# Long two-operand operations of VectorE cut into pieces of 256 columns, in a graph transformer kernel

## The chip, the core and the metric

The kernel runs on one core of a Trainium2 chip. The metric is the time of one execution on the device in microseconds; three runs of the kernel before took 1823.44, 1827.87 and 1831.53 us. All arithmetic of note is in 32-bit floats. A time in the profile is counted from the start of its span.

## The reference

3125 nodes with 256 features, 50000 edges sorted by destination. After a layer norm of x (`xn`) two branches are added to x: a graph attention over the edges, and four layers of linear attention with a feed-forward part. A last feed-forward block with a selection of rows follows. Cut to what matters here:

```
# graph branch, 8 heads of 32
q = xn @ Wq + bq;  k = xn @ Wk + bk;  v = xn @ Wv + bv
logits = einsum('ehd,ehd->eh', q[dst], k[src]) / sqrt(32)
expv   = exp(logits - segment_max(logits, dst)[dst])
agg    = segment_sum(expv / denom[dst] * v[src], dst)
y      = layernorm(xn + gelu(agg + xn @ Wskip + bskip))

# mix branch, each of 4 layers
h = layernorm(x)
q = softmax(h @ Wq * s, axis=features);  k = softmax(h @ Wk * s, axis=nodes);  v = h @ Wv
x = x + (q @ (k.T @ v per head)) @ Wo + bo
x = x + gelu(layernorm(x) @ W1 + b1) @ W2 + b2
```

## The kernel before, in words

The 3125 nodes are 25 tiles of 125 rows, one row per partition; five tiles are a group. The 50000 edges are 400 per partition, taken five at a time: 80 batches. Each engine runs its own instruction stream in program order, and semaphores tie the streams. There is no scheduler: the order of the work is written out, and a table (`edge_table`) says at which tile of which stage of the mix layers a half of a batch's edge work stands.

The graph branch's tables (`q_tab`, and `kv_tab` with keys and values) are stored to memory first. Then the four mix layers run, and the edge work of the graph branch is interleaved with them. A layer has four stages:

- projection, called stage a: for each tile TensorE transposes and multiplies by the weights, ScalarE copies queries and keys with values out, and VectorE keeps a running maximum of the keys (L796). For each group of query tiles VectorE subtracts the row maxima (L780, L781), ScalarE takes the exponential, and VectorE divides by the sums (L786 to L788). In stage a that is done for three groups of five, in the feed-forward stage for the other two.
- keys: the maxima over all nodes are found, VectorE subtracts them from the keys in chunks of 2, 3, 5, 5, 5, 3 and 2 tiles (L828), ScalarE takes the exponential (L1205), TensorE sums keys by values (L1420).
- attention: ten tiles of the attention product ahead of the feed-forward part.
- feed-forward: 25 tiles of up and down products (L1346, L1355) with the other fifteen attention tiles (L1443) among them.

A batch of edges has two halves on VectorE. The first: wait for the gathered rows of queries and of keys with values, multiply them (L710, 1280 columns in place), reduce to logits (L716), two scans for the segment maxima (L722, L723), subtract (L725). ScalarE takes the exponential (L1121), and in its own stream it waits for those logits before it goes on to later tiles. The second half: multiply the carried row (L738, 264 columns) and the five rows of values (L741, 1320 columns) by the weights, five dependent multiply-adds (L754), and the sums are stored to a log. Layer 0's stage a has 8 halves, that of each other layer 11; the keys' stage has 2, the attention stage 3, the feed-forward stage 25 (24 in the last layer).

GpSimd issues the gathers: five for queries (L512) and five for keys with values (L519) per batch, each fetching one row per partition with row numbers that lie in SBUF. Batch b + 2 takes the buffers of batch b: its queries' gathers wait for L716 of batch b, its keys' and values' for L741. SyncE issues the stores and the loads of weights; the 2 MB of feed-forward weights of the next layer are requested when the last down product of a layer is done.

After the last layer a closing phase loads the last row of each node's run from the log, joins runs across partitions, and computes the last block.

Of the kernel before, what the change touches and what calls it, by code (L numbers as in the profile page):

```python
# [7 lines left out]
ALU = mybir.AluOpType  # L8
# [3 lines left out]
N, E, HID, HEADS, LAYERS, FF = 3125, 50000, 256, 8, 4, 1024  # L12
DH = HID // HEADS
P = 125
NT = N // P
G = 5
NG = NT // G
C = HID // 128
# [98 lines left out]
def gps_kernel(nc, A, out):  # L117
    ctx = ExitStack()
    with ctx:
# [462 lines left out]
        def _(v):  # L582
# [121 lines left out]
            def logits_first(b):  # L704


                k = b % 2
                v.wait_ge(e_q[k], GATHERED * (b // 2 + 1))
                v.wait_ge(e_kv[k], GATHERED * (b // 2 + 1))
                nc.vector.tensor_tensor(Q[:, k, :, :], Q[:, k, :, :], KV[:, k, :, 0:HID], ALU.mult).then_inc(e_prod, 1)  # L710

# [15 lines left out]
            def sums_first(b):  # L727
# [7 lines left out]
                if b:  # L735
# [4 lines left out]
                                                 w[:, :, 0:1].to_broadcast([P, HEADS, VW]), ALU.mult))  # L740
                nc.vector.tensor_tensor(S[:, k, :, 0:AW].rearrange("p t (h w) -> p t h w", h=HEADS),  # L741
                                        KV[:, k, :, HID:KVW].rearrange("p t (h w) -> p t h w", h=HEADS),
                                        w[:, :, 1:1 + T].rearrange("p h t -> p t h").unsqueeze(3).to_broadcast([P, T, HEADS, VW]),
                                        ALU.mult).then_inc(e_kv_used, 1)
                return n
# [31 lines left out]
            def shifted_queries(L, g):  # L777
                v.wait_ge(q_read, L * NT + g * G + G)
                rows = group(qe, g).rearrange("p j (h d) -> p (j h) d", d=DH)
                link(nc.vector.tensor_reduce(out=s40[:, :], in_=rows, axis=AX.X, op=ALU.max))  # L780
                nc.vector.tensor_tensor(rows, rows, s40[:, :].unsqueeze(2).to_broadcast([P, G * HEADS, DH]), ALU.subtract).then_inc(qsub, 1)  # L781

            def query_sums(L, g):
# [3 lines left out]
                link(nc.vector.reciprocal(qsum[:, :], qsum[:, :]))  # L787
                nc.vector.tensor_tensor(rows, rows, qsum[:, :].unsqueeze(2).to_broadcast([P, G * HEADS, DH]), ALU.mult).then_inc(q_norm, 1)  # L788

            v.wait_ge(gp_stored, TABLES_STORED)  # L790
            for L in range(LAYERS):
# [34 lines left out]
                for x, n in enumerate(CHUNKS):  # L826
                    rows = keys_of[:, i:i + n, :, :]
                    nc.vector.tensor_tensor(rows, rows, kmx_b.rearrange("p (c f) -> p c f", c=C).unsqueeze(1).to_broadcast([P, n, C, 128]),  # L828
                                            ALU.subtract).then_inc(kd, 1)
                    i += n  # L830
                    edges(EDGES["k", L, x])
# [718 lines left out]
```

## Time and profile before

| | |
|---|---|
| median of three runs | 1827.87 us (1823.44 to 1831.53) |
| the profiled execution | 1828.56 us, span 1826.5 us |
| VectorE busy | 1251.6 us (69%), 2790 instructions |
| TensorE busy | 1586.9 us (87%) |
| GpSimd busy | 1174.5 us (64%), 882 instructions |
| ScalarE busy | 1044.7 us (57%) |
| granted TensorE clock, mean | 0.937 of full speed |

Busy shares are means over stages with different limits. In the stretches of the layers the stages follow each other as: stage a of layer 0 from 129.5 us, its feed-forward stage from 280.4; layer 1 from 484.6, layer 2 from 845.9, layer 3 from 1192.0; the closing phase from 1565.6 us. The issue of a gather is GpSimd's own work and counts as busy; time in which the engine stands still inside such an instruction is counted as busy as well. Idle time of an engine that nothing waits for costs nothing.

### The profile page before, as it was taken

What the parts mean: (1) busy time and instruction counts of PE and PEld (TensorE: products, weight loads), DVE (VectorE), ACT (ScalarE), POOL (GpSimd) and SP (SyncE); (2) the same over time, 40 slices, a digit from 0 to 9 for tenths busy, and PEclk for the clock granted to TensorE, in tenths of its full rate; (3) what the DMA queues carried; (4) which work ended last, traced back from release to release, by engine and by line L of the source; (5) the groups of instructions that cost most, each with busy time, mean ns of one, the idle gap of its engine ahead of it and who ended that gap; (6) DMA issues with size and microseconds to landing.
All of it is one profiled execution on the core that took longest, in us unless ns stands there. A gap on an engine that the chain in (4) does not pass through costs nothing. (4 is left out here: it accounts for less than half of the span.)

```text
span 1826.5 us, 26244 instructions
## 1 busy us (share of the span) xinstructions
PE 1586.9 (87%) x8971; PEld 1300.4 (71%) x8971; DVE 1251.6 (69%) x2790; ACT 1044.7 (57%) x2782; POOL 1174.5 (64%) x882
## 2 busy tenths in 40 slices
PE   5989578999976799997956999978657999589999
PEld 3445368999744699995546999945557999478998
DVE  6337776877787678666976877679746865578623
ACT  2647436666664376665724776666336777259633
POOL 3418876878888768788887778888845877240000
PEclk9989888999997899998988999989878999799999
DMA  7666565556765655568557555685794555320002
GB/s 170 192 176 165 155 153 146 147 151 173 190 169 158 172 130 156 154 175 200 145 148 166 148 159 160 168 202 156 176 195 131 155 152 167 89 53 1 1 1 71
DMA packets 206237, 263.79 MB, mean 144 GB/s; under 512 B 119412, under 2 KB 151918, under 8 KB 206106
## 3 DMA queue, kind: packets, MB, share of 16 engines
q0 software_dynamic: 148128, 164.73, 36.7%
q1 hardware_dynamic: 56370, 95.84, 18.7%
q10 hardware_dynamic: 1608, 1.56, 0.3%
q8 instruction: 72, 1.18, 0.3%
q14 instruction: 59, 0.48, 0.1%
HBM read 190.42 MB, written 70.70 MB: 143 GB/s over the span
## 5 line engine op out<-in xcount | busy, mean ns | idle before, releaser
L519 POOL DMA_INDIRECT KV<-kv_tab,src_i x400 | 550.9, 1377 | 158.2 <-issue 120.0
L512 POOL DMA_INDIRECT QWB<-q_tab,dst_i x400 | 549.3, 1373 | 155.4 <-issue 117.3
L1346 PE MATMUL bank<-hT,w_big 128*128 128x125 f32 x4000 | 476.3, 278 | 0.0
L1346 PEld LDWEIGHTS bank<-hT,w_big 128*128 128x128 f32 x4000 | 466.3, 195 | 0.3
L1355 PE MATMUL bank<-w_down,hg 128*125 128x256 f32 x2000 | 454.1, 380 | 0.0
L1355 PEld LDWEIGHTS bank<-w_down,hg 128*125 128x125 f32 x2000 | 367.2, 188 | 50.8
L1101 ACT ACTIVATE hg<-bank,b_mix 128x125 f32<-128x125 f32 x800 | 226.2, 372 | 69.7 <-PE bank L1346 69.0
L1402 PE MATMUL bank<-w_qkv,hT 128*125 128x512 f32 x400 | 199.5, 623 | 0.0
L1090 ACT ACTIVATE hT<-bank,ln 128x125 f32<-128x125 f32 x200 | 90.1, 451 | 144.9 <-PE bank L1330 140.3
L710 DVE TENSOR_TENSOR QWB<-QWB,KV 125x1280 f32<-125x1280 f32 x80 | 118.8, 1485 | 76.1 <-DMA KV<-kv_tab,src_i 75.0
L754 DVE SCALAR_TENSOR_TENSOR S<-S,same 125x264 f32<-125x264 f32 x320 | 158.7, 496 | 11.3
L1397 PE MATMUL bank<-w_qkv,hT 128*125 128x256 f32 x400 | 111.4, 402 | 36.7 <-ACT hT L1091 36.3
L1330 PEld LDWEIGHTS bank<-ident,xh 125*128 125x128 f32 x400 | 57.0, 146 | 106.5 <-issue 89.6
L1096 ACT ACTIVATE xh<-xm,nmr,rstd 125x256 f32<-125x256 f32 x200 | 117.7, 602 | 8.5 <-issue 8.5
L741 DVE TENSOR_TENSOR S<-KV,E 125x1320 f32<-125x1320 f32 x80 | 122.2, 1528 | 0.0
L1088 ACT ACTIVATE hT<-bank 128x250 f32<-128x250 f32 x150 | 58.4, 389 | 110.3 <-PE bank L1330 109.7
L1402 PEld LDWEIGHTS bank<-w_qkv,hT 128*125 128x125 f32 x400 | 79.1, 198 | 58.9 <-issue 52.4
L1117 ACT ACTIVATE L<-M 125x8 f32<-125x8 f32 x80 | 17.7, 221 | 179.0 <-DVE E L725 152.7
L716 DVE TENSOR_REDUCE L<-QWB 125x40 f32<-125x1280 f32 x80 | 118.5, 1481 | 1.1
L1330 PE MATMUL bank<-ident,xh 125*128 125x125 f32 x400 | 78.0, 279 | 40.0 <-ACT xh L1096 32.9
L1397 PEld LDWEIGHTS bank<-w_qkv,hT 128*125 128x125 f32 x400 | 70.7, 197 | 51.2 <-ACT hT L1091 42.6
L1443 PE MATMUL bank<-m_sb,hT 128*125 128x256 f32 x400 | 106.8, 390 | 0.1
(244 smaller groups left out, 2173.1 us busy)
## 6 DMA issues: line engine op xcount, KB each, us to landing
log<-S SPq DMA_DIRECT2D x80, 595.0 KB
QWB<-q_tab,dst_i POOLq DMA_INDIRECT x400, 4.6
KV<-kv_tab,src_i POOLq DMA_INDIRECT x400, 5.4
kv_tab<-kvs SPq DMA_DIRECT2D x5, 1137.5 KB
log<-S SPq DMA_DIRECT2D x80, 69.1 KB
w_big<-in_L_mix_W SPq DMA_DIRECT2D x4, 1024.0 KB, 10.1
w_down<-in_L_mix_W SPq DMA_DIRECT2D x4, 1024.0 KB, 19.2
xm<-in_x SPq DMA_DIRECT2D x5, 560.0 KB
```

What stands on the lines that cost most here:

```text
L512: gp.indirect_dma_start(out=Q[:, b % 2, t, :], out_offset=None, in_=q_tab, in_offset=bass.IndirectOffsetOnAxis(ap=dst_i[:, b * T + t:b * T ...
L519: gp.indirect_dma_start(out=KV[:, b % 2, t, :], out_offset=None, in_=kv_tab, in_offset=bass.IndirectOffsetOnAxis(ap=src_i[:, b * T + t:b * ...
L710: nc.vector.tensor_tensor(Q[:, k, :, :], Q[:, k, :, :], KV[:, k, :, 0:HID], ALU.mult).then_inc(e_prod, 1)
L716: nc.vector.tensor_reduce(out=L7[:, k, :, 1:1 + T].rearrange("p h t -> p t h"), in_=Q[:, k, :, :].rearrange("p t (h d) -> p t h d", d=DH), ...
L741: nc.vector.tensor_tensor(S[:, k, :, 0:AW].rearrange("p t (h w) -> p t h w", h=HEADS), KV[:, k, :, HID:KVW].rearrange("p t (h w) -> p t h ...
L754: ins = nc.vector.scalar_tensor_tensor(out=S[:, k, t, 0:AW], in0=before, scalar=same[:, b * T + t:b * T + t + 1], in1=S[:, k, t, 0:AW], op ...
L1101: ins = nc.scalar.activation(hg[:, i % 2, 4 * half + k, :], psH(i, half)[:, k, :], function, bias=bias[:, 4 * half + k:4 * half + k + 1])
L1330: ins = nc.tensor.transpose(psT(key)[:, c, :], rows[:, c * 128:(c + 1) * 128], ident[0:P, 0:P])
L1346: ins = mm(psH(i, half)[:, k, :], w_big[:, c, (4 * half + k) * 128:(4 * half + k + 1) * 128], columns_in[:, c, :], start=(c == 0), stop=(c ...
L1355: ins = mm(psY(i), hg[:, i % 2, k, :], w_down[:, k, :], start=False, stop=(k == KC - 1))
L1397: ins = mm(psQ(i), columns_in[:, c, :], w_qkv[:, c, 0:HID], start=(c == 0), stop=(c == C - 1))
L1402: ins = mm(psKV(i), columns_in[:, c, :], w_qkv[:, c, HID:3 * HID], start=(c == 0), stop=(c == C - 1))
```

## The change

Five of VectorE's operations in the layers are issued in pieces, one per edge (L710, L741), per tile of a group (L781, L788) or per tile of a chunk (L828). The same elements are computed by the same formula; the semaphore of each operation is raised by its last piece. No wait is added or taken away, and no other engine's stream changes.

```diff
--- before.py
+++ after.py
@@ -707,7 +707,9 @@
                 k = b % 2
                 v.wait_ge(e_q[k], GATHERED * (b // 2 + 1))
                 v.wait_ge(e_kv[k], GATHERED * (b // 2 + 1))
-                nc.vector.tensor_tensor(Q[:, k, :, :], Q[:, k, :, :], KV[:, k, :, 0:HID], ALU.mult).then_inc(e_prod, 1)
+                for t in range(T):
+                    ins = nc.vector.tensor_tensor(Q[:, k, t, :], Q[:, k, t, :], KV[:, k, t, 0:HID], ALU.mult)
+                ins.then_inc(e_prod, 1)
 
             def logits_second(b):
 
@@ -738,10 +740,11 @@
                 n = mark(nc.vector.tensor_tensor(carried.rearrange("p (h w) -> p h w", h=HEADS),
                                                  S[:, 1 - k, T - 1, 0:AW].rearrange("p (h w) -> p h w", h=HEADS),
                                                  w[:, :, 0:1].to_broadcast([P, HEADS, VW]), ALU.mult))
-                nc.vector.tensor_tensor(S[:, k, :, 0:AW].rearrange("p t (h w) -> p t h w", h=HEADS),
-                                        KV[:, k, :, HID:KVW].rearrange("p t (h w) -> p t h w", h=HEADS),
-                                        w[:, :, 1:1 + T].rearrange("p h t -> p t h").unsqueeze(3).to_broadcast([P, T, HEADS, VW]),
-                                        ALU.mult).then_inc(e_kv_used, 1)
+                for t in range(T):
+                    ins = nc.vector.tensor_tensor(S[:, k, t, 0:AW].rearrange("p (h w) -> p h w", h=HEADS),
+                                                  KV[:, k, t, HID:KVW].rearrange("p (h w) -> p h w", h=HEADS),
+                                                  w[:, :, 1 + t:2 + t].to_broadcast([P, HEADS, VW]), ALU.mult)
+                ins.then_inc(e_kv_used, 1)
                 return n
 
             def sums_second(b, n):
@@ -778,14 +781,22 @@
                 v.wait_ge(q_read, L * NT + g * G + G)
                 rows = group(qe, g).rearrange("p j (h d) -> p (j h) d", d=DH)
                 link(nc.vector.tensor_reduce(out=s40[:, :], in_=rows, axis=AX.X, op=ALU.max))
-                nc.vector.tensor_tensor(rows, rows, s40[:, :].unsqueeze(2).to_broadcast([P, G * HEADS, DH]), ALU.subtract).then_inc(qsub, 1)
+                for j in range(G):
+                    heads = slice(j * HEADS, (j + 1) * HEADS)
+                    ins = nc.vector.tensor_tensor(rows[:, heads, :], rows[:, heads, :],
+                                                  s40[:, heads].unsqueeze(2).to_broadcast([P, HEADS, DH]), ALU.subtract)
+                ins.then_inc(qsub, 1)
 
             def query_sums(L, g):
                 v.wait_ge(qexp, L * NG + g + 1)
                 rows = group(qe, g).rearrange("p j (h d) -> p (j h) d", d=DH)
                 link(nc.vector.tensor_reduce(out=qsum[:, :], in_=rows, axis=AX.X, op=ALU.add))
                 link(nc.vector.reciprocal(qsum[:, :], qsum[:, :]))
-                nc.vector.tensor_tensor(rows, rows, qsum[:, :].unsqueeze(2).to_broadcast([P, G * HEADS, DH]), ALU.mult).then_inc(q_norm, 1)
+                for j in range(G):
+                    heads = slice(j * HEADS, (j + 1) * HEADS)
+                    ins = nc.vector.tensor_tensor(rows[:, heads, :], rows[:, heads, :],
+                                                  qsum[:, heads].unsqueeze(2).to_broadcast([P, HEADS, DH]), ALU.mult)
+                ins.then_inc(q_norm, 1)
 
             v.wait_ge(gp_stored, TABLES_STORED)
             for L in range(LAYERS):
@@ -824,10 +835,11 @@
                 link(nc.vector.tensor_copy(kmx_b[:, :], psX[0:P, 256:512]))
                 i = 0
                 for x, n in enumerate(CHUNKS):
-                    rows = keys_of[:, i:i + n, :, :]
-                    nc.vector.tensor_tensor(rows, rows, kmx_b.rearrange("p (c f) -> p c f", c=C).unsqueeze(1).to_broadcast([P, n, C, 128]),
-                                            ALU.subtract).then_inc(kd, 1)
-                    i += n
+                    for i in range(i, i + n):
+                        ins = nc.vector.tensor_tensor(keys_of[:, i, :, :], keys_of[:, i, :, :], kmx_b.rearrange("p (c f) -> p c f", c=C), ALU.subtract)
+                    ins.then_inc(kd, 1)
+                    i += 1
+
                     edges(EDGES["k", L, x])
 
                 v.wait_ge(ctx_done, L + 1)
```

On VectorE, around the second batch of layer 0's stage a, the order before was this (QWB holds the gathered queries, KV the gathered keys and values, S the sums, E the weights, qe the queries of a group, kmx the running maximum):

```order
L786 TENSOR_REDUCE qsum<-qe 125x40
L787 RECIPROCAL qsum<-qsum 125x40
L788 TENSOR_TENSOR qe<-qe,qsum 125x1280
L796 TENSOR_TENSOR kmx<-kmx,kvs 125x256 x2
L738 TENSOR_TENSOR hd<-S,E 125x264
L741 TENSOR_TENSOR S<-KV,E 125x5x264
L754 SCALAR_TENSOR_TENSOR S<-hd,same,S 125x264
```

and now it is this, with lines moved by the inserted code:

```order
L793 TENSOR_REDUCE qsum<-qe 125x40
L794 RECIPROCAL qsum<-qsum 125x40
L797 TENSOR_TENSOR qe<-qe,qsum 125x256 x5
L807 TENSOR_TENSOR kmx<-kmx,kvs 125x256 x2
L740 TENSOR_TENSOR hd<-S,E 125x264
L744 TENSOR_TENSOR S<-KV,E 125x264 x5
L757 SCALAR_TENSOR_TENSOR S<-hd,same,S 125x264
```

Nothing has changed places; the two long rows have become five of a fifth each.

In the keys' stage of layer 0, VectorE's order before (kvs holds the keys, xh the spread maxima):

```order
L824 COPY xh<-bank 125x256
L828 TENSOR_TENSOR kvs<-kvs,xh 125x2x2x128
L828 TENSOR_TENSOR kvs<-kvs,xh 125x3x2x128
L828 TENSOR_TENSOR kvs<-kvs,xh 125x5x2x128
L710 TENSOR_TENSOR QWB<-QWB,KV 125x1280
L716 TENSOR_REDUCE L<-QWB 125x5x8
```

and now:

```order
L835 COPY xh<-bank 125x256
L839 TENSOR_TENSOR kvs<-kvs,xh 125x2x128 x10
L711 TENSOR_TENSOR QWB<-QWB,KV 125x256 x5
L718 TENSOR_REDUCE L<-QWB 125x5x8
```

The first three chunks are ten pieces in a row, and five more for the edges follow; the chunks are still handed on after 2, 5 and 10 tiles.

## Rows read from the trace of the kernel before

The windows in groups 1 and 9 have these columns: stretch and its length; busy us and count of TensorE's matmuls, its weight loads, VectorE, ScalarE and GpSimd; granted clock; DMA share; GB/s.

**Rows 1.** Busy us (and count) per engine, clock: layer 1's four stages.
```profile
484.60:580.60 96.00, 75.96 (x246) 43.69 (x246) 76.56 (x130) 54.92 (x144) 78.46 (x58) 0.90 0.68 180
580.60:605.90 25.30, 17.43 (x114) 15.35 (x115) 18.85 (x30) 7.86 (x14) 20.90 (x15) 0.82 0.61 163
605.90:633.70 27.80, 17.55 (x85) 14.13 (x85) 19.31 (x52) 9.94 (x30) 18.93 (x16) 0.88 0.65 155
633.70:834.90 201.20, 201.19 (x1361) 186.66 (x1359) 147.83 (x331) 133.73 (x360) 155.46 (x116) 0.99 0.58 156
```

**Rows 2.** VectorE's waits (total us, times, longest), stage a, layers 0 to 3.
```profile
DVE QWB L710 <- DMA KV<-kv_tab,src_i: 10.4, 2, 7.6
...
DVE QWB L710 <- DMA KV<-kv_tab,src_i: 11.7, 2, 6.2
...
DVE kmx L796 <- ACT kvs L1193: 8.4, 3, 5.7
DVE QWB L710 <- DMA KV<-kv_tab,src_i: 5.3, 1, 5.3
...
DVE QWB L710 <- DMA KV<-kv_tab,src_i: 9.7, 2, 8.0
```

**Rows 3.** Timeline of VectorE, layer 1's stage a: start us, us, idle before.
```profile
483.60 2.14 DVE L754 SCALAR_TENSOR_TENSOR S<-S,same 125x264 f32<-125x264 f32 x4
...
511.61 1.49 DVE L710 TENSOR_TENSOR QWB<-QWB,KV 125x1280 f32<-125x1280 f32 x1 [6.18 <-DMA KV<-kv_tab,src_i]
...
576.20 1.51 DVE L710 TENSOR_TENSOR QWB<-QWB,KV 125x1280 f32<-125x1280 f32 x1 [5.52 <-DMA KV<-kv_tab,src_i]
```

**Rows 4.** Page, groups: operation, count, busy us, mean ns, idle before.
```profile
L519 POOL DMA_INDIRECT KV<-kv_tab,src_i x400 | 550.9, 1377 | 158.2 <-issue 120.0
L512 POOL DMA_INDIRECT QWB<-q_tab,dst_i x400 | 549.3, 1373 | 155.4 <-issue 117.3
...
L710 DVE TENSOR_TENSOR QWB<-QWB,KV 125x1280 f32<-125x1280 f32 x80 | 118.8, 1485 | 76.1 <-DMA KV<-kv_tab,src_i 75.0
```

**Rows 5.** Timelines of GpSimd and VectorE around 503 us.
```profile
502.17 1.21 POOL L512 DMA_INDIRECT QWB<-q_tab,dst_i  x1 [0.30 <-issue]
503.68 2.50 POOL L512 DMA_INDIRECT QWB<-q_tab,dst_i  x1 [0.30 <-issue]
...
503.60 1.49 DVE L781 TENSOR_TENSOR qe<-qe,s 125x1280 f32<-125x1280 f32 x1
```

**Rows 6.** Timeline of VectorE around 118 us.
```profile
118.49 0.41 DVE L661 TENSOR_TENSOR kvs<-bank,hg 125x256 f32<-125x256 f32 x1
118.82 0.41 DVE L662 TENSOR_TENSOR kvs<-bank,hg 125x256 f32<-125x256 f32 x1
```

**Rows 7.** Timelines of GpSimd and VectorE around 374 us.
```profile
373.99 1.27 POOL L512 DMA_INDIRECT QWB<-q_tab,dst_i  x1 [0.30 <-issue]
...
373.73 0.43 DVE L738 TENSOR_TENSOR hd<-S,E 125x264 f32<-125x264 f32 x1 [1.38 <-ACT E L1121]
374.08 1.53 DVE L741 TENSOR_TENSOR S<-KV,E 125x1320 f32<-125x1320 f32 x1
375.53 0.42 DVE L601 BATCH_NORM_STATS2 bst<-xm 125x6 f32<-125x256 f32 x1
```

**Rows 8.** VectorE's waits in layer 1's feed-forward stage.
```profile
DVE xm L851 <- PE bank L1443: 24.5, 10, 3.3
```

**Rows 9.** Busy us (and count) per engine in four stretches of gathering.
```profile
134.40:207.20 72.80, 68.62 (x234) 39.96 (x233) 59.55 (x82) 51.43 (x130) 60.91 (x40) 0.97 0.59 149
403.50:501.90 98.40, 96.85 (x600) 83.56 (x599) 71.23 (x170) 65.14 (x177) 80.39 (x60) 1.00 0.67 177
502.10:569.80 67.70, 56.24 (x180) 32.39 (x179) 56.94 (x82) 41.09 (x107) 55.76 (x40) 0.90 0.61 165
1126.00:1209.40 83.40, 82.35 (x499) 70.05 (x498) 59.76 (x138) 56.03 (x152) 67.84 (x52) 1.00 0.70 184
```

**Rows 10.** Page, DMA issues: KB each, us to landing.
```profile
w_down<-in_L_mix_W SPq DMA_DIRECT2D x4, 1024.0 KB, 19.2
```

## The prediction

> **What bounds the kernel now.** I read the page's groups of section 5 first, then busy time by stage, then VectorE's waits in each stage, then the timelines of GpSimd and VectorE side by side. The reader is to see three things.
>
> First, each of the four mix layers has four stages. In the feed-forward stage ("f") TensorE is busy 201.19 of 201.20 us [rows 1]: nothing that VectorE does there costs time unless it comes more than a tile late. In the projection stage ("a", up to the transposes of the key maxima) TensorE is busy only 75.96 of 96.00 us, and VectorE has 76.56. The short key stage and the first ten attention tiles after it (25.3 and 27.8 us) also leave TensorE a third idle. So a change on VectorE is paid, or pays, in these 149 us of a layer.
>
> Second, in stage a VectorE waits for one thing of size: L710 for a gathered batch of keys and values, 10.4, 11.7, 5.3 and 9.7 us in the four layers [rows 2]. In layer 1 (counted from 0) these are 6.18 us before 511.61 and 5.52 us before 576.20 [rows 3]. The second stands right ahead of the stage's last maximum, on which the key stage waits. In program order ScalarE needs that batch's logits before it goes on to the next tile, so the first holds up TensorE too.
>
> Third, why are the gathers late? The 800 gathers of edges average 1377 and 1373 ns [rows 4], and about 0.30 us of issue stands between two. An undisturbed one takes 1.21 us: 502.17 [rows 5]. The one that starts at 503.68 takes 2.50 us. L781, a two-operand operation with both operands in SBUF, runs from 503.60 to 505.09 (1.49 us), and the gather ends 1.09 us after it. So a gather that starts while such an operation runs waits for the operation's end; only a remainder under 0.12 us costs nothing (1.21 - 1.09). Above 1.21 us lie 400 x 0.167 + 400 x 0.163 = 132 us of GpSimd's time [rows 4]. It is well explained by the operations that are cut: 160 edge operations, 40 of queries, 28 of keys. Gathers start every 1.65 us, a long operation blocks for 1.49 - 0.12 = 1.37 us and the mean wait is half of it, so one costs 1.37 / 1.65 x 0.685 = 0.57 us, and 228 cost 130 us.
>
> **What the change adds.** VectorE gets 4 more instructions for each of 200 operations (80 at L710, 80 at L741, 20 at L781, 20 at L788), and 100 pieces for 28 key operations: 800 + 72 = 872 more. A piece's own duration is 0.41 us, but independent ones overlap: 118.49 and 118.82 start 0.33 us apart [rows 6]. With both operands in SBUF, 264 columns (L738) to the next start are 0.35 us and 1320 columns (L741) 1.45 us [rows 7]; so 1056 columns are 1.10 us and the fixed part is 0.35 - 0.275 = 0.075 us. The other pair gives 0.33 - 0.267 = 0.063. I take 0.07, between the two and nearer to the pair with SBUF operands: 0.28 us for an operation cut in five, 61 us of VectorE in all. Both ends: 0.063 gives 55 us; if pieces did not overlap at all, 872 x 0.14 (0.41 - 0.27) = 122 us.
>
> Most of it is hidden. In f a layer has 25 edge operations and 4 of queries, 8 us; VectorE still waits there for TensorE at L851, ten times and 2.45 us on average [rows 8], about once per batch of two tiles, against at most 3 x 0.28. Without that cover f would cost up to 8 us per layer. In stage a it is not hidden: layer 0 has 8 + 6 operations, the others 11 + 6, thus 3.9 and 4.8 us. The key stage has 18 more piece starts and one edge operation on the path, 1.5 us. The attention stage has two operations on the path, 0.6 us; in the last layer that goes into a stall of VectorE and ScalarE behind a backlog of transfers. Key and attention stages together: 4 x 1.5 + 3 x 0.6 = 7.8 us.
>
> "VectorE: DVE Perf Modes" of the Trainium skill, in its section on the TRN2 errata (SBUF-source operations), speaks against the change: it says that many small tiles pay a fixed cost per tile, about 150 cycles, and advises at least 512 elements. By that figure 872 pieces would cost an estimated 136 us. This trace's operations that wait for nothing overlap to 0.33 us [rows 6], half of that.
>
> **What it gives back.** The pieces run back to back, so it matters whether a gather gets in between. It does: the gather at 373.99 starts under L738, which ends at 374.16; L741 is already started at 374.08 and runs to 375.61, yet the gather takes 1.27 us, the remainder of L738 plus about 1.1, and not the 2.7 us that waiting for L741 would give [rows 7]. A piece of 0.41 us blocks for its first 0.29 us, and pieces follow every 0.335 us; a gather that starts among them waits (0.29 x 0.29 / 2) / 0.335 = 0.13 us on average, for 1.7 us. One cut operation then costs 0.13 us in place of 0.57: 77% of the stall goes. Bounds: 0 (no gaps) and 100%.
>
> Stage by stage, with the stall as GpSimd's busy time less 1.21 us per gather [rows 9]:
> - Layer 0: before batch 3 (134.4 to 207.2) 40 gathers stall 60.91 - 48.4 = 12.5 us, so batch 3 comes 9.6 us sooner. Of the 10.4 us of waits [rows 2] the later 7.6 goes whole, and 2.0 of the earlier 2.8. Added 3.9: net -5.7.
> - Layer 1: 403.5 to 501.9, 60 gathers, 80.39 - 72.6 = 7.8 us; batch 20 comes 6.0 us sooner. VectorE can be there: the 6.18 us of wait are the room, and at 483.60 it is still with the layer before's last batch [rows 3], itself late from its gathers. Batch 24: another 55.76 - 48.4 = 7.4 us of stall shrinks [rows 9], so its 5.5 goes whole. 14 operations from batch 20 on add 3.9: net -7.6.
> - Layer 2: the 5.3 goes, 17 operations add 4.8, of which some lies in the other waits of the same stretch (8.4 us for ScalarE) [rows 2]: net -1.2.
> - Layer 3: to 1209.4, 52 gathers stall 67.84 - 62.9 = 4.9 us, so 3.8 of the 8.0 goes, and the 1.7 later; 3.9 added: net -1.6.
> Together -16.1 us. The gathers in the last f stage also end sooner, and the last batch's sums, behind which the closing phase loads its rows, by an estimated 1.5 us (half of the stall of its last ten gathers).
>
> Sum: -16.1 + 7.8 - 1.5 = -9.8 us against the profiled execution's 1828.56 us (span 1826.5, 2.1 us around it), which is 0.7 us above the median of 1827.87. That gives 1818 in the median's terms.
>
> **The rivals.**
> A. The gathers' gain is only partly turned into time. The batches come sooner from GpSimd, but they land behind 2 MB of feed-forward weights that are fetched at the start of stage a (w_down lands 19.2 us after issue [rows 10]): batch 20 was issued by 501.9 and used at 511.61, 9.7 us later, batch 24 by 569.8 and at 576.20, 6.4 us later [rows 3, 9]. If the queue and not the issue sets the landing, 6.0 and 3.8 us stay, and the net is 0: 1828. In its milder form half of them stay: 1822.
> B. Slower. The pieces lock the gathers out as one operation did, since five stand back to back without a wait, and now for 1.7 us instead of 1.4. Then stage a pays 3.9 + 3 x 4.8 = 18.3 us, the other stages 7.8, and the gathers are up to 0.28 us later for each operation, which a batch that is waited for passes on (some 5 us): 1828.6 + 31 = 1860 at worst, 1850 with what other waits swallow. It decides if a gather that starts under a piece takes over 1.6 us. The one pair in rows 7 speaks against it; it is not five in a row. "SBUF — State Buffer" of the Trainium skill ("Who interferes with whom") says that a Vector operation with two SBUF inputs contends with a GpSimd read and holds the shared pair for the whole instruction, which agrees with rows 5; it also reports a probe in which tensor_tensor did not stall a GpSimd-issued DMA. If that held here there would be only the cost. Rows 5 contradict it.
> C. Larger gain. With all 37.1 us of waits [rows 2] gone and little of the growth on the path (TensorE's 76 us of busy time for 25 tiles would set stage a's pace), -37.1 + 18.3 + 7.8 = -11; with the growth half hidden it is -37.1 + 13.0 = -24: 1804.
> D. Nothing to be seen: the growth per piece is 0.075 rather than 0.07 and the milder form of A: within 3 us of before.
>
> **Chances.** Forecast 0.48, A and D together (0 to -6 us) 0.30, C 0.10, B 0.12. About 0.5% (9 us) is what a measurement of this kernel can tell from no change. The forecast's own spread (1808 to 1823) lies for two thirds below 1819 (0.32), of A and D a fifth (0.06), and C (0.10): faster by over 0.5% 0.48, within 0.40, slower 0.12. Range 1801 to 1838; the upper end takes in the mild half of B.
>
> **What would show it.** The mean of the gathers falls from 1375 to about 1250 ns (132 - 228 x 0.44 = 32 us of stall left over 800); if it stays above 1330, B's lock is real. Starts of two pieces lie 0.33 to 0.35 us apart. Stage a of layers 0 and 1 shortens by 5 to 8 us, of layers 2 and 3 by 1 to 2 us; L710's waits there fall from 37.1 to under 12 us. The key stage grows by 1.5 us, f stays at 201 us. The forecast is wrong if batches 20 and 61 are still waited for by 6 and 8 us although GpSimd issued them earlier, or if stage a ends later in layers 1 to 3.

## The result and the profile after

The changed kernel takes 1816.64 us (median of 5 runs, 1815.05 to 1819.59), the kernel before 1827.87 (median of 5, 1823.44 to 1835.23). The ratio is 0.9937, interval 0.9914 to 0.996: 0.6% faster, a little over the 0.5% bound. The forecast was 1818, thus 1.4 us off; in the profiled executions, from which its terms were taken, the change is -13.4 us for a forecast of -9.8. That closeness is in part luck: several terms were wrong in opposite directions, and the sum hides that.

The profiled execution's span went from 1826.5 to 1813.1 us. The page of the changed kernel, busy time and the groups that answer to [rows 4] and [rows 10] (operation, count, busy us, mean ns, idle before with its releaser; last row KB each, us to landing):

```profile
PE 1585.0 (87%) x8971; PEld 1300.7 (72%) x8971; DVE 1310.6 (72%) x3662; ACT 1046.5 (58%) x2782; POOL 1115.3 (62%) x882
...
L512 POOL DMA_INDIRECT QWB<-q_tab,dst_i x400 | 521.8, 1305 | 193.8 <-issue 111.9
L519 POOL DMA_INDIRECT KV<-kv_tab,src_i x400 | 519.1, 1298 | 164.9 <-issue 118.9
...
L711 DVE TENSOR_TENSOR QWB<-QWB,KV 125x256 f32<-125x256 f32 x400 | 140.9, 418 | 25.7 <-DMA KV<-kv_tab,src_i 24.6
...
L744 DVE TENSOR_TENSOR S<-KV,E 125x264 f32<-125x264 f32 x400 | 144.2, 426 | 0.0
...
w_down<-in_L_mix_W SPq DMA_DIRECT2D x4, 1024.0 KB, 18.7
```

The rows to read are the gathers (means 1377 and 1373 before, now 1298 and 1305 ns) and VectorE's wait for the landed keys and values (75.0 us before, now 24.6). VectorE's own busy time went from 1251.6 to 1310.6 us, 59 us more. The 140.9 us of L711 against 118.8 for L710 [rows 4] is the price of the edge operation's pieces.

The stall above 1.21 us per gather was 132 us; it is now 521.8 + 519.1 - 800 x 1.21 = 73 us. So 45% of it went, where I had forecast that only 32 us would be left. Sorted by the operation under which a gather starts, 117 us lay under the five operations before and 54 us do now (185 gathers start there before, 200 now). Another 15 us before and 19 us now lie under operations that were not cut (L754, L738 and the running maximum L796, above all).

By stage I take four durations from the timelines of TensorE and VectorE. Stage a runs from the last matmul of the feed-forward stage before (in layer 0, from VectorE's first clearing of the running maximum) to the reduction that takes the maximum over the key maxima ("km", L829 now). The key stage runs from there to the reciprocal rS, attention to the first up product, f to its last matmul. Each cell is before / after in us:

| layer | a | keys | attention | f |
|---|---|---|---|---|
| 0 | 91.1 / 83.8 | 19.4 / 20.4 | 36.4 / 35.5 | 202.2 / 202.1 |
| 1 | 98.8 / 96.1 | 20.0 / 22.7 | 32.3 / 32.4 | 201.2 / 201.2 |
| 2 | 100.5 / 97.8 | 20.7 / 20.5 | 33.6 / 34.0 | 200.8 / 202.0 |
| 3 | 96.6 / 93.8 | 20.0 / 21.0 | 32.6 / 32.6 | 225.9 / 225.2 |

Stage a gave 15.5 us, the key stage took 4.5 us, attention and f together moved by nothing (-0.4 and +0.4), what lies ahead of layer 0 took 0.5, and the closing phase went from 260.9 to 258.0 us. That makes -15.5 + 4.5 + 0.5 - 2.9 = -13.4, the span's difference.

Layer 1's four stages in the changed kernel, with the columns of [rows 1]. The stretches end where the stages of the table end, which is up to 4.6 us off the bounds in [rows 1], so that only the last one can be set beside its row there:

```profile
475.80:571.90 96.10, 76.20 (x253) 44.08 (x250) 80.95 (x197) 56.30 (x147) 74.19 (x58) 0.91 0.70 180
571.90:594.60 22.70, 16.01 (x102) 14.93 (x102) 18.29 (x50) 7.22 (x11) 19.65 (x11) 0.76 0.44 114
594.60:626.90 32.30, 19.36 (x92) 15.35 (x93) 21.70 (x67) 10.32 (x31) 24.91 (x20) 0.89 0.72 173
626.90:828.20 201.30, 201.28 (x1361) 186.73 (x1359) 157.07 (x453) 133.76 (x360) 148.54 (x118) 0.99 0.60 160
```

In f VectorE has 9.2 us more to do (157.07 against 147.83) and the stage is 201 us long as before: TensorE covers it. In the key stage TensorE is idle for 22.70 - 16.01 = 6.7 us, and GpSimd shows 11 spans with a mean of 1.79 us there, the longest mean of the four. That is where the remaining stall is dense. Of the 2.7 us by which this stage grew, 1.2 us are TensorE's own: the same 102 matmuls took 14.77 us before, at a granted clock of 0.79, and take 16.01 at 0.76.

VectorE's waits in that stage a (us in total, times, longest), which answer to [rows 2]:

```profile
DVE QWB L711 <- DMA KV<-kv_tab,src_i: 6.3, 1, 6.3
DVE kmx L807 <- ACT kvs L1205: 3.1, 2, 1.8
DVE km L829 <- PE bank L1421: 0.8, 1, 0.8
```

Over the four layers this wait is 0.2, 6.3, 0 and 3.9 us, 10.4 in place of 37.1. Of layer 1's two waits one went and one stayed. The wait that stayed, in the timelines of GpSimd (the last gather of batch 20) and of VectorE:

```profile
489.63 1.38 POOL L519 DMA_INDIRECT KV<-kv_tab,src_i  x1 [0.30 <-issue]
...
497.47 0.42 DVE L807 TENSOR_TENSOR kmx<-kmx,kvs 125x256 f32<-125x256 f32 x1
504.23 1.43 DVE L711 TENSOR_TENSOR QWB<-QWB,KV 125x256 f32<-125x256 f32 x4 [6.34 <-DMA KV<-kv_tab,src_i]
```

The batch was issued by 491.01, and VectorE stands from 497.89 to 504.23 for it. Counted from the start of the stage (482.5 before, 475.8 now), the batch was issued after 19.4 us and is now issued after 15.2, but it is used after 28.4 us against 29.1. It was issued 4.2 us sooner and landed only 0.7 us sooner. By the trace's landings, its last gather landed 9.7 us after its issue ended before, and 13.1 us now.

The second surprise is in the key stage. Timeline of GpSimd in the changed kernel:

```profile
575.54 1.30 POOL L512 DMA_INDIRECT QWB<-q_tab,dst_i  x1 [0.30 <-issue]
577.15 4.10 POOL L512 DMA_INDIRECT QWB<-q_tab,dst_i  x1 [0.30 <-issue]
581.55 1.36 POOL L512 DMA_INDIRECT QWB<-q_tab,dst_i  x1 [0.31 <-issue]
583.22 1.42 POOL L512 DMA_INDIRECT QWB<-q_tab,dst_i  x1 [0.30 <-issue]
584.95 5.73 POOL L512 DMA_INDIRECT QWB<-q_tab,dst_i  x1 [0.30 <-issue]
590.98 1.22 POOL L519 DMA_INDIRECT KV<-kv_tab,src_i  x1 [0.30 <-issue]
```

and of VectorE in the same time (start, us to the end of the last of the group, count):

```profile
574.66 3.44 DVE L839 TENSOR_TENSOR kvs<-kvs,xh 125x256 f32<-125x256 f32 x10
578.02 0.43 DVE L740 TENSOR_TENSOR hd<-S,E 125x264 f32<-125x264 f32 x1
578.36 1.80 DVE L744 TENSOR_TENSOR S<-KV,E 125x264 f32<-125x264 f32 x5
580.28 0.49 DVE L757 SCALAR_TENSOR_TENSOR S<-hd,same,S 125x264 f32<-125x264 f32 x1
580.81 2.08 DVE L757 SCALAR_TENSOR_TENSOR S<-S,same 125x264 f32<-125x264 f32 x4
582.80 5.12 DVE L839 TENSOR_TENSOR kvs<-kvs,xh 125x256 f32<-125x256 f32 x15
587.84 1.76 DVE L711 TENSOR_TENSOR QWB<-QWB,KV 125x256 f32<-125x256 f32 x5
589.63 1.49 DVE L718 TENSOR_REDUCE L<-QWB 125x40 f32<-125x1280 f32 x1
```

The gather at 577.15 ends at 581.25, 1.09 us after the five L744 end (580.16). It was shut out by the last pieces of L839, by L740 and by all five of L744. The one at 584.95 ends at 590.68, 1.08 us after the five L711 (589.60): 4.5 us of shut-out under a row of about fourteen pieces. But the gather at 583.22 starts under the same row and takes only 1.42 us. So a row of pieces sometimes lets a gather in and sometimes not. In the whole trace 22 gathers that start under a piece of the five operations get in only behind an instruction that began after them. They wait 28 us beyond the end of the piece they start under, and 19 us of that fall on five gathers in the key stages. Most of the others wait for one or two pieces more.

### The profile page after: what moved, and what is told of

Its sections match the earlier page's. It is cut to its first block and busy times, and to the rows that moved or that the text cites. A ratio compares the mean times of both kernels' runs of the same rounds, so it can differ in the third digit from the quotient of the medians.

```text
span 1813.1 us, 27116 instructions
## 1 busy us (share of the span) xinstructions
PE 1585.0 (87%) x8971; PEld 1300.7 (72%) x8971; DVE 1310.6 (72%) x3662; ACT 1046.5 (58%) x2782; POOL 1115.3 (62%) x882
## 3 DMA queue, kind: packets, MB, share of 16 engines
q1 hardware_dynamic: 56370, 95.84, 19.2%
## 5 line engine op out<-in xcount | busy, mean ns | idle before, releaser
L512 POOL DMA_INDIRECT QWB<-q_tab,dst_i x400 | 521.8, 1305 | 193.8 <-issue 111.9
L519 POOL DMA_INDIRECT KV<-kv_tab,src_i x400 | 519.1, 1298 | 164.9 <-issue 118.9
L711 DVE TENSOR_TENSOR QWB<-QWB,KV 125x256 f32<-125x256 f32 x400 | 140.9, 418 | 25.7 <-DMA KV<-kv_tab,src_i 24.6
L744 DVE TENSOR_TENSOR S<-KV,E 125x264 f32<-125x264 f32 x400 | 144.2, 426 | 0.0
L718 DVE TENSOR_REDUCE L<-QWB 125x40 f32<-125x1280 f32 x80 | 118.4, 1481 | 1.1
```

What stands on the lines that cost most here:

```text
L512: gp.indirect_dma_start(out=Q[:, b % 2, t, :], out_offset=None, in_=q_tab, in_offset=bass.IndirectOffsetOnAxis(ap=dst_i[:, b * T + t:b * T ...
L519: gp.indirect_dma_start(out=KV[:, b % 2, t, :], out_offset=None, in_=kv_tab, in_offset=bass.IndirectOffsetOnAxis(ap=src_i[:, b * T + t:b * ...
L711: ins = nc.vector.tensor_tensor(Q[:, k, t, :], Q[:, k, t, :], KV[:, k, t, 0:HID], ALU.mult)
L718: nc.vector.tensor_reduce(out=L7[:, k, :, 1:1 + T].rearrange("p h t -> p t h"), in_=Q[:, k, :, :].rearrange("p t (h d) -> p t h d", d=DH), ...
L744: ins = nc.vector.tensor_tensor(S[:, k, t, 0:AW].rearrange("p (h w) -> p h w", h=HEADS), KV[:, k, t, HID:KVW].rearrange("p (h w) -> p h w" ...
```

## The experiments

All ratios are against the kernel before, run on the same chip. "After" is the changed kernel. The edits are shown shortened: `...` stands for arguments that are left out, and so are the semaphores where they stay as they were.

**Edge operations alone.** L710 and L741 are cut, queries and keys stay whole:

```diff
-nc.vector.tensor_tensor(Q[:, k, :, :], Q[:, k, :, :], KV[:, k, :, 0:HID], ALU.mult)
+for t in range(T): ins = nc.vector.tensor_tensor(Q[:, k, t, :], Q[:, k, t, :], KV[:, k, t, 0:HID], ALU.mult)
 (and L741 in the same way; nothing else)
```

> Only the two edge operations (L710, L741) are cut in five; the query and key operations stay whole. Theory: GpSimd's stall under whole operations is the cause, so 160 of 228 operations bring about 70% of the relief (gathers' mean 1375 to about 1320 ns against 1302 with all cut), VectorE grows by 45 us instead of 61, and the keys' stage keeps its old length. Time about 1817, within 3 us of the fully cut kernel. Rival (each piece on the path costs, the relief hardly counts): 1822 or more, since the stage a waits that went would need the query cuts as well.

Measured: 1805.97 us (1803.62 to 1806.68), ratio 0.9881 [0.986, 0.9902], 22 us under before. I had looked for about 1817, so this missed by 11 us, and it was the most telling miss: part of the change is better than the whole of it, with intervals that don't touch (0.9902 against 0.9914). The gathers' means (1304 and 1297 ns) are those of the full change, so the difference is not in how much they stall but in what is on the path: key stages of 20.8, 20.3, 19.7 and 20.3 us, and stage a of layer 1 at 91.1 us with a shorter wait for batch 20.

```profile
DVE QWB L711 <- DMA KV<-kv_tab,src_i: 3.3, 1, 3.3
```

**Growth alone.** Three reductions (L716, L780, L786), which read one operand, are cut in five; the two-operand operations stay whole:

```diff
+for t in range(T):
+    ins = nc.vector.tensor_reduce(out=L7[:, k, :, 1 + t], in_=Q[:, k, t, :]..., axis=AX.X, op=ALU.add)
 (and the maxima and sums of the queries in the same way)
```

> The growth alone: the three reductions of the layers (L716, L780, L786; one operand each, no stall of gathers in the trace of before) are cut in five, 480 more instructions of VectorE, and the two-operand operations stay whole. Theory: 0.07 us per extra instruction in stage a and the key and attention stages, 0.28 us x (8 + 6 + 3 x 17 in stage a counting reductions of first halves and queries only: 4 + 6 and 3 x (6 + 6) = 46 operations, plus 1 in the key and 1 or 2 in the attention stages) = about 15 us slower at most; part of it lies in VectorE's waits for gathers, so 4 to 12 us slower: 1832 to 1840. The gathers' mean stays at 1375 ns. Rival (extra instructions are free, VectorE has slack enough): 1828, no difference.

Measured: 1830.47 us (1826.26 to 1835.15), ratio 1.0017 [1.0, 1.0034], +2.5 us, less than the 4 to 12 that I had looked for and barely clear of nothing. From its page:

```profile
L512 POOL DMA_INDIRECT QWB<-q_tab,dst_i x400 | 554.2, 1386 | 159.9 <-issue 117.4
L519 POOL DMA_INDIRECT KV<-kv_tab,src_i x400 | 548.8, 1372 | 155.1 <-issue 120.1
...
L717 DVE TENSOR_REDUCE L<-QWB 125x8 f32<-125x256 f32 x400 | 137.6, 412 | 1.1
```

The gathers stall as before (1386 and 1372 ns), so cutting a one-operand operation relieves nothing. VectorE is busy for 28 us more (1279.7 against 1251.6), 19 of them at L717 (137.6 against 118.4 us whole, in the changed kernel), and that costs about 2 us net. This run also warns: its layer 0 is 6.4 us shorter in stage a and layer 1 4.1 us longer. A shift of a few us decides which gather meets which operation, and moves whole waits from layer to layer.

**Relief without growth.** L710 and L741 stay whole but read one operand. The kernel thus leaves out the products by keys and by weights, and its output is not the reference's; the instructions, waits and gathers are as many as before:

```diff
-nc.vector.tensor_tensor(Q[:, k, :, :], Q[:, k, :, :], KV[:, k, :, 0:HID], ALU.mult)
+nc.vector.tensor_reduce(out=Q[:, k], in_=Q[:, k] (innermost axis of 1), axis=AX.X, op=ALU.add)
 (and L741: reads the values alone)
```

> Relief without growth: L710 and L741 are each one whole operation of the same number of columns, but with one operand read (a reduction over an axis of length 1); the products by keys and by weights are left out. Same durations (about 1.48 and 1.53 us), no added instruction. Theory: no gather waits under them any more (mean of the gathers about 1240 ns, the rest being queries, keys and L754), and there is no growth: 10 to 15 us faster than the changed kernel, 1802 to 1807. Rival (the stall of gathers is not what the two operands do, or it does not set the time): mean stays near 1375 ns and time at 1828.

Measured: 1784.29 us (1783.04 to 1785.43), ratio 0.9765 [0.9745, 0.9786], -44 us. That is 18 us under the nearer end of the 1802 to 1807 that I had looked for: the relief was worth more than I had priced it.

```profile
L512 POOL DMA_INDIRECT QWB<-q_tab,dst_i x400 | 508.9, 1272 | 189.9 <-issue 113.3
L519 POOL DMA_INDIRECT KV<-kv_tab,src_i x400 | 509.1, 1273 | 161.1 <-issue 119.1
...
L710 DVE TENSOR_REDUCE QWB<-QWB 125x1280 f32<-125x1280 f32 x80 | 118.2, 1478 | 20.2 <-DMA KV<-kv_tab,src_i 19.0
...
L742 DVE TENSOR_REDUCE S<-KV 125x1320 f32<-125x1320 f32 x80 | 121.6, 1520 | 0.0
```

The operations last as long as before (1478 and 1520 ns) and the same number are issued. The second operand in SBUF is gone (the kind of operation has changed with it), and 82 of the 132 us of stall went too. All 120 gathers that start under L710 or L742 with more than 0.13 us of it left take 1.21 or 1.22 us; 37 of the 50 us of stall that stay lie under the query and key operations, which still read two. This shows that the length alone does not hold the gathers. It agrees with a rule of the Trainium skill ("SBUF — State Buffer", "Who interferes with whom"): an instruction of VectorE with at most one SBUF input, outside its two-port modes, doesn't contend with GpSimd.

**Keys whole.** The full change without its last hunk:

```diff
 (L711, L744, the two query operations: in pieces, as after)
+rows = keys_of[:, i:i + n, :, :]
+nc.vector.tensor_tensor(rows, rows, kmx_b...to_broadcast([P, n, C, 128]), ALU.subtract).then_inc(kd, 1)
```

> Edges and queries cut in five, the key operations whole. It tells apart what the query cuts and the key cuts cost on top of the kernel with only the edges cut (1806.0 against 1816.6 with all cut). Theory 1: the key pieces are the larger part, because a gather can be shut out of the whole row of ten or fifteen pieces (one gather of 4.5 us in the keys' stages of layers 0, 1 and 3) and the subtraction is on the path: time about 1809. Theory 2: the query pieces are it, 2 x 0.28 us for each of twenty groups and twelve of them in stage a: time about 1814.

Measured: 1809.03 us (1806.03 to 1815.02), ratio 0.9901 [0.9875, 0.9926]; the difference to after is 7.6 us in the medians, with intervals that overlap a little. It is the first theory's 1809. The traces bear it out: the key stages are 19.6, 20.3, 19.7 and 20.3 us (4.7 less in all than after), stage a of layer 1 is 92.5 us (3.6 less), and the gathers' means are 1285 and 1281 ns, 15 us less stall. Under the key operations alone it is 9 us whole and 22 us in pieces: the pieces of the keys made the stall larger, not smaller. To the edges alone it lacks 3 us, which these intervals can't separate.

**Key pieces with a gap.** The full change, but each piece of the keys waits for the one before it:

```diff
-    ins = nc.vector.tensor_tensor(keys_of[:, i, :, :], ..., ALU.subtract)
+    link(nc.vector.tensor_tensor(keys_of[:, i, :, :], ..., ALU.subtract))
```

> All cut, but each key piece waits for the end of the one before it, so that the port falls free for about 0.1 us between two. Theory: a gather is shut out of a row of pieces because the next piece has started before the one it waits for ends; with gaps no gather in the keys' stage takes more than about 1.6 us (4.5 to 6.1 us in the changed kernel). VectorE pays 100 x 0.18 us more, 4.6 us per layer and all on the path: 1828 to 1834, slower than the changed kernel. Rival (the long gathers come from something else, such as the queue of descriptors): they stay at 4.5 us and more.

Measured: 1826.98 us (1818.47 to 1832.45), ratio 0.9989 [0.997, 1.0007]. Its key stages are 25.3, 26.2, 25.8 and 26.2 us, 3.5 to 5.3 more each. Its group of key pieces (count, busy us, mean ns, idle before), and then its timeline of GpSimd over layer 1's key stage:

```profile
L839 DVE TENSOR_TENSOR kvs<-kvs,xh 125x256 f32<-125x256 f32 x100 | 43.0, 430 | 6.2 <-DVE kvs L839 1.0
```

```profile
578.82 1.21 POOL L512 DMA_INDIRECT QWB<-q_tab,dst_i  x1 [0.30 <-issue]
580.33 1.21 POOL L512 DMA_INDIRECT QWB<-q_tab,dst_i  x1 [0.30 <-issue]
581.85 1.41 POOL L512 DMA_INDIRECT QWB<-q_tab,dst_i  x1 [0.30 <-issue]
583.56 1.30 POOL L512 DMA_INDIRECT QWB<-q_tab,dst_i  x1 [0.30 <-issue]
585.17 1.41 POOL L512 DMA_INDIRECT QWB<-q_tab,dst_i  x1 [0.30 <-issue]
586.89 1.36 POOL L519 DMA_INDIRECT KV<-kv_tab,src_i  x1 [0.31 <-issue]
```

The 6.2 us of idle time before the 100 pieces are gaps of 0.06 us on average. With them no gather takes over 1.42 us in the place where two took 4.10 and 5.73, and none over 1.48 in the four key stages. That shows what shuts them out: pieces with no gap between them. The cure costs more than it gives, since the key stage is on the path.

**Weights later.** The full change, and SyncE requests the feed-forward weights of layers 1 to 3 behind stage a's log stores and not ahead of them:

```diff
 for L in range(LAYERS):
-    ffn_weights(L)
+    if L == 0: ffn_weights(L)
     for i in range(NT): log_stores(EDGES["a", L, i])
+    if L: ffn_weights(L)
```

> The changed kernel with one line moved: the feed-forward weights of layers 1 to 3 are requested after the last log store of stage a instead of ahead of the first. Theory: the waits that are left at L711 in stage a of layers 1 and 3 (6.3 and 3.9 us) are gathers that land behind those 2 MB, so both go and the kernel gains 5 to 10 us on the changed one: 1807 to 1812. Rival (those gathers are late for another reason, or the weights are then late for the feed-forward stage): the waits stay and the time is 1816 or more.

Measured: 1806.98 us (1804.75 to 1810.53), ratio 0.9895 [0.9872, 0.9918]. The same two rows as above, of this kernel:

```profile
489.96 1.25 POOL L522 DMA_INDIRECT KV<-kv_tab,src_i  x1 [0.30 <-issue]
...
498.35 1.76 DVE L714 TENSOR_TENSOR QWB<-QWB,KV 125x256 f32<-125x256 f32 x5
```

Batch 20 is issued by 491.21, as in the changed kernel (491.01), and used at 498.35 with no wait, where that kernel waits until 504.23. Stage a of layer 1 falls from 96.1 to 89.8 us and that of layer 3 from 93.8 to 89.8: the 6.3 and 3.9 us of the two waits, whole. Its last gather lands 4.3 us after its issue ended, where it was 13.1 us. So the weights held up the landing, and my rival A was true of this batch. The kernel as a whole is 9.7 us under the changed one in the medians; the intervals just overlap.

**Edges alone, weights later.** The first experiment and the last together:

> Only the edges cut, and the feed-forward weights of layers 1 to 3 requested after stage a. Theory: the two gains are of different waits, but the edges-only kernel has only 3.3 us left at batch 20 and about as much at batch 61, so the late weights bring 4 to 8 us instead of 10: 1798 to 1802. Rival (the gain of the late weights in the fully cut kernel was the same time that the whole queries give): 1805 to 1807, no difference from edges only.

Measured: 1809.34 us (1805.91 to 1811.21), ratio 0.9901 [0.9885, 0.9918]: no gain over the edges alone (0.9881), where I had looked for 1798 to 1802. The two improvements don't add up. VectorE's timeline in layer 1 shows where one wait came back:

```profile
558.13 0.95 DVE L802 TENSOR_TENSOR kmx<-kmx,kvs 125x256 f32<-125x256 f32 x2
564.85 1.43 DVE L714 TENSOR_TENSOR QWB<-QWB,KV 125x256 f32<-125x256 f32 x4 [5.77 <-DMA KV<-kv_tab,src_i]
```

Batch 20 is not waited for any more (issued by 490.8, used at 498.5), but batch 24 now is, for 5.8 us: it was issued only 6.6 us before its use. The wait has moved down the stage. Layer 3 has the same pair: with the edges alone batch 61 was waited for by 5.9 us, now it is batch 65, by 5.4. The trace says in part why: SyncE requests the weights at 559.04, right behind batch 24's last issue (558.24), and that gather lands after 6.5 us, against 4.7 with the edges alone. The rest, the later issue, wasn't tested.

**The second operand in PSUM.** Edges in pieces, weights late, and the key operations whole with the spread maxima read in PSUM, where TensorE leaves them; the copy to SBUF goes:

```diff
-link(nc.vector.tensor_copy(kmx_b[:, :], psX[0:P, 256:512]))
-    nc.vector.tensor_tensor(rows, rows, kmx_b.rearrange("p (c f) -> p c f", c=C)..., ALU.subtract)
+    nc.vector.tensor_tensor(rows, rows, psX[0:P, 256:512].rearrange("p (c f) -> p c f", c=C)..., ALU.subtract)
```

> As the one before, and the whole key operations read the spread maxima where TensorE left them in PSUM, so that they have one operand in SBUF; the copy to SBUF goes away. Theory: no gather waits under the key operations (28 of them, 16 us of stall), and 0.5 us of copy per layer goes from the path: 1 to 4 us faster than the same kernel without it, 1795 to 1800. Rival (the keys' stage is not bound by gathers and VectorE reads PSUM no faster): within 1 us of it.

Measured: 1802.71 us (1801.36 to 1802.79), ratio 0.9859 [0.9843, 0.9876], key stages 20.3, 19.8, 19.2 and 19.8 us. The time lies above the 1795 to 1800 that I had looked for, but it is 6.6 us under the same kernel with both operands in SBUF (1809.34), with intervals that don't touch. That difference takes in the copy that went, some 0.5 us per layer. In the key stage of layer 1, VectorE and then GpSimd:

```profile
580.39 4.34 DVE L833 TENSOR_TENSOR kvs<-kvs,bank 125x1280 f32<-125x1280 f32 x4
...
580.31 1.25 POOL L515 DMA_INDIRECT QWB<-q_tab,dst_i  x1 [0.30 <-issue]
581.86 1.21 POOL L522 DMA_INDIRECT KV<-kv_tab,src_i  x1 [0.30 <-issue]
583.37 1.21 POOL L522 DMA_INDIRECT KV<-kv_tab,src_i  x1 [0.30 <-issue]
584.88 1.27 POOL L522 DMA_INDIRECT KV<-kv_tab,src_i  x1 [0.30 <-issue]
```

Under 4.34 us of whole two-operand operations the gathers take 1.21 to 1.27 us, and in the whole trace all 16 that start under such an operation with more than 0.13 us of it left take 1.21 or 1.22. It is the same kind of operation, and it lasts as long (1481 ns for 1280 columns, 1486 before). Together with the one-operand kernel this shows that the lock hangs on the second operand in SBUF, and here it can be avoided without one more instruction. For the edge operations this wasn't tried: their operands are gathered rows and weights in SBUF, and the kernel gives all eight PSUM banks to TensorE's products.

**Three variants of it**, to see which part of the last kernel carries it. Keys read in PSUM in each; first edges and queries in pieces with the weights late, then the same with the edges in pieces of three and two (768 and 512 columns), then edges alone in pieces with the weights early, as in the kernel before.

> Edges and queries cut in five, key operations whole with their second operand in PSUM (no copy), feed-forward weights of layers 1 to 3 requested after stage a. With the queries whole and the weights late, batch 24 was waited for by 5.8 us in layer 1, since GpSimd still loses 1.5 us and more under a whole query operation; with the queries cut and the weights late no batch of that stage was. Theory: the relief of the queries is worth its growth only once the weights are out of the way, so this one beats both of its relatives: late weights with all cut (1807) less the cost of the key pieces (7.6): 1797 to 1801. Rival (query pieces cost what they give in any company): 1803 or more, as with the queries whole.

> The same, but L710 and L741 are cut in two (three edges and two) in place of five. VectorE's growth on the edges falls from 0.28 to 0.07 us per operation (34 us in all), and the mean wait of a gather under one rises: pieces of 0.87 and 0.60 us give (0.75 x 0.75 + 0.48 x 0.48) / 2 / 1.65 = 0.24 us per operation against 0.13 for five by the arithmetic of the prediction. Theory (the two count about alike in stage a): 160 x 0.11 = 18 us more of stall against 34 us less of VectorE: within 4 us of five pieces, on the faster side. Rival (relief is what counts): 5 us slower or more.

> Edges cut in five, queries whole, key operations whole with the second operand in PSUM and no copy, weights requested where they were. Tells whether the late weights bring anything in this company: with them the time was 1802.7. Theory from the edges-only pair (1806.0 early, 1809.3 late): early weights are as good or better, 1800 to 1803. Rival: late weights had helped this one, 1806 or more.

Measured: 1801.60 us (1798.47 to 1804.73), ratio 0.9847 [0.9808, 0.9886]; 1799.15 (1797.38 to 1808.79), 0.9846 [0.9801, 0.989]; 1805.17 (1800.86 to 1810.53), 0.9859 [0.9816, 0.9903]. The first is just above the 1797 to 1801 looked for, the second keeps within 4 us of it as its theory had it, and the third lies between its theory (1800 to 1803) and its rival (1806 or more). Nothing tells these apart, nor from the one before. They are some 1.5% faster than the kernel before, and all four are faster than the changed kernel by intervals that don't touch. Whether five pieces or two, late weights or early, makes no difference that shows.

## Why the prediction was right, and where it was wrong

- **What stalls the gathers: right.** An operation with two operands in SBUF holds a gather until its end. Before the change 175 gathers start under such a long operation with more than 0.13 us of it left, and 172 of them end 1.08 to 1.09 us after it. The one-operand kernel and the one with an operand in PSUM show it from the other side.
- **Price of a piece: right.** Five pieces end after 1.76 to 1.80 us against 1.49 and 1.53 for the whole operation (0.27 us; forecast 0.28), and VectorE's busy time grew by 59 us (forecast 61). The tiles of 256 columns cost less than half of the 136 us that I had estimated from "VectorE: DVE Perf Modes" of the Trainium skill (TRN2 errata): pieces that wait for nothing start 0.335 us apart (L711) and 0.344 (L744), too close to pay the fixed cost in full.
- **Share of the stall that goes: wrong, 45% for 77%.** The step that failed is "a gather that starts among them waits 0.13 us on average". It let a gather in at the end of every piece. The pair that I took for it at 374 us [rows 7] is one of the cases where that holds. In 22 others the gather is shut out for one or more further pieces, at worst until the row and what follows without a gap has ended: 28 us. So 54 us stayed under the pieces where 30 were forecast. A second step failed with it: 130 of the 132 us were put down to the operations that are cut, by a mean wait worked out as if gathers started all the time. It was 117, and 19 us now lie under other operations, which the change doesn't touch, where 2 were forecast. The two come to the 41 us between 73 and 32. The sign posted at "above 1330" wasn't reached (1298 and 1305 ns), so rival B as priced did not come, but its mechanism is real and was given too little room in the forecast.
- **Stage a: the sum right (-15.5 for -16.1), the parts not.** Layer 0 -7.3 for -5.7, layer 1 -2.7 for -7.6, layer 2 -2.7 for -1.2, layer 3 -2.8 for -1.6. Layer 1's term failed at "batch 20 comes 6.0 us sooner": it was issued 4.2 us sooner within the stage, but its landing hangs on the weights' transfer, which starts with the stage. That is rival A at one batch of the three; the weights-late kernel shows it by giving back 6.3 us. Batch 24's 5.5 us went as forecast, and so did 4.1 of the 8.0 at batch 61 (forecast 3.8). That batch too lands 11.5 us after its issue before and 11.9 now, against 4.7 with the weights late; why the earlier issue came through there and not at batch 20 isn't shown. My sign "wrong if batches 20 and 61 are still waited for by 6 and 8 us" came true for batch 20 alone. That stages a of layers 0 and 1 shorten by 5 to 8 us held for layer 0 alone, and layers 2 and 3 gave more than the 1 to 2 us. That the waits fall under 12 us is right (10.4).
- **Layers 0, 2 and 3: mis-sized.** They gave 12.8 us for a forecast of 8.5. The growth of 3.9 to 4.8 us per stage was put almost wholly on the path. The growth-only kernel costs 2.5 us net for a similar growth (four pieces more at each of 80 + 40 operations, 0.24 us for each of the 80), so most of such growth may be hidden. This comparison is only a rough one, since that run also shifted its phases.
- **Key stage and attention: half of it.** Forecast +7.8, measured +4.1: the key stage grew by 1.0, 2.7, -0.2 and 1.0 for 1.5 each, and attention by nothing for 0.6 each. That the pieces of the keys are a loss is right in direction; their price for the whole kernel, 7.6 us by the keys-whole kernel, is larger than their stage shows, since they also held up gathers.
- **f at 201 us: right** (202.1, 201.2, 202.0; the last layer 225.2 for 225.9). **Closing -1.5: -2.9**, the same sign. The loads from the log began 2.9 us after the last down product before and begin 0.2 us after it now, so that nearly all of this wait went and not the half of ten gathers' stall.

So the total was close by luck in part: one term was too large by 4.9 us (layer 1), and five others were too small or too dear by 1.2 to 3.7 us each. What stays open is what decides if a gather gets in. The moment of its start has a part in it. Over the eight kernels here with two-operand pieces of 256 columns in a row and no gaps made between them, a start 0.08 to 0.16 us after a piece's was shut out beyond that piece in 75 of 614 cases, a later one than 0.24 us in 51 of 364, and none of 367 was at the other moments. But most gathers that start at 0.08 to 0.16 us get in all the same, and no kernel here set that moment.

## What to carry to other kernels

Where VectorE's long operations hold up GpSimd's gathers, first ask if one operand can be read in PSUM or the operation do with one: that removed the lock here without one more instruction, while cutting removed 45% of the stall and cost 0.07 us per piece. Cut only where VectorE's growth is covered and where the stalled gathers are waited for; on the path (here the key stage) the pieces lose. And before a batch that is issued earlier is counted as a gain, see what else its data lands behind: a use that keeps its distance from the stage's start, and not from the issue, gives it away.

## What the hardware showed that I had not expected

- A row of small two-operand operations without a gap can shut a gather out for what is left of the row: 4.10 and 5.73 us for one that takes 1.21 alone. Gaps of 0.06 us on average between the pieces end it (none above 1.48 us in the key stages). The Trainium skill ("SBUF — State Buffer", "Who interferes with whom") says of VectorE's two-port modes that whoever issues first gets the pair of ports shared with GpSimd for the whole instruction, and that an instruction with two SBUF inputs contends as well. This trace agrees for single operations with two operands in SBUF (end plus 1.08 us) and shows more than that for rows of them.
- With one operand from PSUM (16 gathers), or one operand alone (120), gathers run beside VectorE's operations of 1.5 us at 1.21 or 1.22 us.
- A gathered batch takes longer to land behind 2 MB of weights: 13.1 and 11.9 us from the end of the last issue to its landing in the changed kernel (batches 20 and 61), against 4.3 and 4.7 us with the weights moved.
